# Decoder layer on one core: VectorE's five bias dot products moved behind the low parts of A, of the first tile and of the context

## The chip, the cores and the metric

The kernel runs on one core of one Trainium2 chip. The metric is the device time of one execution in microseconds (us); lower is better. Five engines work side by side, each with its own instruction stream in a fixed order: TensorE (PE, with its weight loads shown as PEld), VectorE (DVE), ScalarE (ACT), GpSimd (POOL) and SyncE (SP), which here only starts DMAs. They meet at semaphores.

## The reference, cut to what matters

Two batches of 1024 tokens with 256 channels go through self-attention, cross-attention to 154 context rows, and an expert layer. The change touches what prepares the self-attention:

```python
Q = jnp.einsum('bsd,de->bse', x, Wq) + bq      # x is layer-normed
K = jnp.einsum('bsd,de->bse', x, Wk) + bk
V = jnp.einsum('bsd,de->bse', x, Wv) + bv
scores = jnp.einsum('bqd,bkd->bqk', Q, K) * scale
weights = jax.nn.softmax(scores, axis=-1)
return jnp.einsum('bqk,bkd->bqd', weights, V)
```

The kernel never forms Q and K. It forms A = Wq Wk^T once, and folds the biases in: Wq·bk gives one number per input channel (`wqbk`), Wk·bq another (`cb`), and bq·bk a single number (`qk`). `wqbk` is put beside Wv as two more columns, so that the matmul that makes a tile's V also makes the tile's bias term of the scores.

## The kernel before, in words

The kernel has three stages, each a block of its own; all engines end one before the next starts. The first, which the change is in, prepares everything: it loads x and the weights, makes A, the layer-normed x tiles (transposed), V of each tile, and from the context the folded keys `KW` and values `VW` of the cross-attention. The second loops over 16 tiles of 128 tokens. The third is the expert layer.

Every operand of a matmul is kept as two parts, high and low, and each product takes three matmuls (`product`, lines 460 to 464). So each result goes the same way: PE makes it in PSUM, ACT copies the high part out, DVE subtracts to get the low part, and PE may then use it.

In the first stage the order on PE, ACT and DVE is that of one list, `items`, written out at lines 186 to 202. Its head is: `at0, at1` (transposed Wq and Wk), `am0, am1` (the two halves of A, tiles `Ah` and `Al`), `T0` (transpose of the first x tile, `xhTh` and `xhTl`), `cn0, cn1` (transposed context, `cnTh` and `cnTl`), `T1`, `wq0, wq1` (transposed query weights of the cross-attention, `wqTh` and `wqTl`), `kv0` (first keys, `kTh` and `kTl`), `kv1`, `V0` (V of the first tile), `kv2`, `T2`, `kv3`, `V1` and on.

The names and lines that matter:
- The dot products: five instructions at line 428, all on DVE, each with both inputs in SBUF (`wqr` or `wkr` or `bqb` with `bkb` or `bqb`). They wait for the loads of both biases (`bias_ld`) and count `dots_done`.
- ACT, ahead of `kv0`: it splits the value weights (`split_high(2)`, line 342), waits for all five `dots_done` (line 352), and copies `wqbk` into the high extra columns of `wvh` (line 354, `wcol_hi`). Only then does it take the high parts of `kv0`, `kv1` and `V0`.
- DVE, ahead of its `kv0`: it waits for `wcol_hi` and makes the low extra columns of `wvl` (line 437, two instructions of 128x2, both inputs in SBUF, `wcol_lo`).
- PE, ahead of `V0`: it waits for `wcol_lo` (line 545). `V0` uses `wvh` and `wvl`. Ahead of `kv0` it waits for the low parts of both context units and for two splits of POOL (lines 497 and 498).
- POOL: it normalises the x tiles (`xh`, line 331), two ahead of the transposes, and makes the low parts of big weights (`split_lo`, line 289): of Wv and of the key weights behind the second `xh` (t == 2), of the value weights behind the third (t == 3). The latter waits for ACT's `split_high(2)`.
- `keep_warm` (line 128) is a row of matmuls on ones whose result nobody reads: 32 at the start, 14 ahead of `am0`, 18 ahead of `kv0`, more at the ends of stages.

Of the kernel before, what the change touches and what calls it, by code (L numbers as in the profile page):

```python
# [18 lines left out]
ALU = mybir.AluOpType  # L19
# [43 lines left out]
def build(nc, x, ctx_in, Wq, bq, Wk, bk, Wv, bv, g1, b1, g2, b2, WqX, Wkv, Wout, bout, Wr, br, W1, fb1, W2, fb2, out):  # L63
# [9 lines left out]
    with ExitStack() as whole:  # L73
        def sem(ctx, name):
            return ctx.enter_context(nc.semaphore(name))
# [67 lines left out]
        def low_g(bank, k):  # L143
            return nc.vector.scalar_tensor_tensor(out=GTl[:, k, :], in0=ps[:, bank, k * 2 * P:(k + 1) * 2 * P], scalar=cb[:, k:k + 1],
                                                  in1=GTh[:, k, :].bitcast(F32), op0=ALU.add, op1=ALU.subtract)
# [30 lines left out]
        with ExitStack() as ph:  # L176
# [4 lines left out]
            Q = {n: sem(ph, "a_" + n) for n in names}  # L181
# [24 lines left out]
            def pieces(q):  # L206

                bank = ps[:, 4 + number[q] % 4, :]
                kind, j = q[0], q[1]
                if kind == "at":  # L210
                    return bank.rearrange("p (e d) -> p e d", e=KB), (aqh, akh)[j][:], (aql, akl)[j][:]
                if kind == "wq":
                    return bank.rearrange("p (j d) -> p j d", j=2), wqTh[:, 2 * j:2 * j + 2, :], wqTl[:, 2 * j:2 * j + 2, :]
                if kind == "am":
                    return bank[:, 0:D], Ah[:, j, :], Al[:, j, :]
                if kind == "cn":
                    return cnf[:, j, :], cnTh[:, j, :], cnTl[:, j, :]
                if kind == "kv":
                    hi, lo = (kTh, kTl) if j < 4 else (vTh, vTl)
                    return bank[:, 0:B * M], hi[:, j % 4, :], lo[:, j % 4, :]  # L220
                if kind == "kw":
                    _, k, h = q
                    hi, lo = (w[:].rearrange("p (b k h m) -> p b k h m", b=B, k=KB, h=H)[:, :, k, h, :] for w in (KWh, KWl))
                    return bank[:, 0:B * M].rearrange("p (b m) -> p b m", b=B), hi, lo
                if kind == "vw":
                    o = q[1] * NBLK + VWG[q[2]][0]
                    hi, lo = (w[:].rearrange("p (n d) -> p n d", d=D)[:, o:o + 3:2, :] for w in (VWh, VWl))
                    return bank.rearrange("p (n d) -> p n d", n=2), hi, lo
                o = (j * NBLK + H) * D
                return bank[0:RK, :], VWh[0:RK, o:o + 2 * D], VWl[0:RK, o:o + 2 * D]  # L230
# [149 lines left out]
            @block.vector  # L380
            def _(dve):
                v = nc.vector

                def x_stats(tiles):
                    for t in tiles:
                        c = t // 4
                        if t % 4 == 0:
                            dve.wait_ge(x_in[c], 16)
                        v.bn_stats(xst[:, t, :], xr3[:, t, :]).then_inc(Q["xstat"], 1)
                        if t % 4 == 3:  # L390
                            for i in range(4 * c, t + 1):
                                dve.wait_ge(Q["xstat"], 4 * c + i + 1)
                                v.bn_aggr(xmv[:, i, :], xst[:, i, :]).then_inc(Q["xstat"], 1)
                            dve.wait_ge(Q["xstat"], 8 * c + 8)
                            v.tensor_scalar(xmv[:, 4 * c:t + 1, 1], xmv[:, 4 * c:t + 1, 1], EPS, None, ALU.add).then_inc(Q["xvar"], 1)
                            v.tensor_scalar(xnm[:, 4 * c:t + 1], xmv[:, 4 * c:t + 1, 0], -1.0, None, ALU.mult).then_inc(Q["xvar"], 1)

                def unit_low(q):
                    dve.wait_ge(Q["unit_hi"], number[q] + 1)
                    if q[0] == "g":  # L400
                        for k in range(KB):
                            last = low_g(4 + number[q] % 4, k)
                        last.then_inc(Q["unit_lo"], 1)
                        return
                    src, hi, lo = pieces(q)
                    v.tensor_tensor(lo, src, hi.bitcast(F32), ALU.subtract).then_inc(Q["unit_lo"], 1)

                dve.wait_ge(Q["ctx_ld"], 16)
                for a in range(4):
                    v.bn_stats(cst[:, a, :], ctx_n[:, a, :]).then_inc(Q["cstat"], 1)  # L410
                for a in range(4):
                    dve.wait_ge(Q["cstat"], 4 + a)
                    v.bn_aggr(cmv[:, a, :], cst[:, a, :]).then_inc(Q["cstat"], 1)
                dve.wait_ge(Q["cstat"], 8)
                v.tensor_scalar(cmv[:, :, 1], cmv[:, :, 1], EPS, None, ALU.add).then_inc(Q["cvar"], 1)
                x_stats(range(4))
                unit_low(("at", 0))
                unit_low(("at", 1))
                dve.wait_ge(Q["crstd"], 1)
                for a in range(4):  # L420
                    v.tensor_scalar(ctx_n[:, a, :], ctx_n[:, a, :], cmv[:, a, 0:1], crs[:, a:a + 1],
                                    ALU.subtract, ALU.mult).then_inc(Q["cz"], 1)

                dve.wait_ge(Q["bias_ld"], 32)
                for n, (w, bias, to) in enumerate(((wqr[:, 0, :], bkb, wqbk[:, 0:1]), (wqr[:, 1, :], bkb, wqbk[:, 1:2]),
                                                   (wkr[:, 0, :], bqb, cb[:, 0:1]), (wkr[:, 1, :], bqb, cb[:, 1:2]),
                                                   (bqb[:], bkb, qk[:]))):
                    v.tensor_tensor_reduce(prod[:, n, :], w, bias[:], 1.0, 0.0, ALU.mult, ALU.add, to).then_inc(Q["dots_done"], 1)
                dve.wait_ge(Q["dots_done"], 5)
                for q in items:  # L430
                    kind, t = q[0], q[1]
                    if kind == "at":
                        continue
                    if q == ("kv", 0):
                        dve.wait_ge(Q["wcol_hi"], 2)
                        for k in range(KB):
                            v.tensor_tensor(wvl[:, k, D:D + 2], wqbk[:, k:k + 1].broadcast_to([P, 2]), wvh[:, k, D:D + 2].bitcast(F32),
                                            ALU.subtract).then_inc(Q["wcol_lo"], 1)
                    if q == ("T", 1):
                        x_stats((4, 5))  # L440
                    if q == ("V", 0):
                        x_stats((6, 7))
                    if kind == "T" and 2 <= t < T - 6:
                        x_stats((t + 6,))
                    if kind == "T":
                        dve.wait_ge(Q["xt_hi"], t + 1)
                        b, o = t // TB, (t % TB) * P
                        hi, lo = (w[:].rearrange("p (b k n) -> p b k n", b=B, k=KB)[:, b, :, o:o + P] for w in (xhTh, xhTl))
                        v.tensor_tensor(lo, ps[:, t % 2, 0:D].rearrange("p (k n) -> p k n", k=KB), hi.bitcast(F32), ALU.subtract).then_inc(Q["xt_lo"], 1)
                    elif kind == "V":  # L450
                        dve.wait_ge(Q["v_hi"], t + 1)
                        c = slice(t * D, (t + 1) * D)
                        v.tensor_tensor(Vl[:, c], ps[:, 2 + t % 2, 0:D], Vh[:, c].bitcast(F32), ALU.subtract)
                        v.tensor_tensor(u[:, t:t + 1], ps[:, 2 + t % 2, D:D + 1], qk[:], ALU.add).then_inc(Q["v_lo"], 1)
                    else:
                        unit_low(q)
# [101 lines left out]
        with ExitStack() as ph:  # L558
# [41 lines left out]
            Q = {n: sem(ph, n) for n in names}  # L600
# [997 lines left out]
```

## Time and profile before

| what | value |
|---|---|
| median of 3 runs | 405.66 us |
| lowest and highest | 405.04 and 409.76 us |
| profiled execution, first to last instruction (span) | 402.6 us |
| median less that span | 3.06 us |
| PE busy | 366.3 us, 91% |
| DVE busy | 300.5 us, 75% |
| ACT busy | 195.6 us, 49% |
| POOL busy | 181.6 us, 45% |

The profile comes from one execution, and shows its span and no other time of it, so a change inside the span is worked out in the span's microseconds and added to the median. The first stage ends at about 68 us.

### The profile page before, as it was taken

To read this page: it belongs to the slowest core of one execution; us is meant where nothing else is said; L and a number is where in the kernel's file an instruction comes from.
4 is the path that set the end of the run, shared out by engine and by line. 5 is a ranking of instruction groups with operands and counts; after the bars stand their busy time and mean duration, and the time that the engine had idled before them with its cause. 6 is when DMAs were issued, how large, how long until landed. Compare 5 with 4: busy or idle time off the path is not lost. (4 is left out here: it accounts for less than half of the span.)

```text
span 402.6 us, 8802 instructions
## 1 busy us (share of the span) xinstructions
PE 366.3 (91%) x2697; PEld 336.9 (84%) x2697; DVE 300.5 (75%) x937; ACT 195.6 (49%) x594; POOL 181.6 (45%) x227
## 2 busy tenths in 40 slices
PE   6799997898999999999999999999999977558991
PEld 6687787786999999999999999999999876458991
DVE  4989764446767787977978878778798887734884
ACT  2756653235445543545346444464355719106950
POOL 2978550025145162461632615426245786410365
PEclk9999999899999999999999999999999999869997
DMA  7906000100000000000000019400000000006111
GB/s 175 363 31 204 10 2 9 34 0 2 0 2 13 20 25 15 14 13 26 13 13 13 13 49 350 176 10 18 13 5 15 18 5 13 19 21 214 46 62 39
DMA packets 19097, 20.95 MB, mean 52 GB/s; under 512 B 2698, under 2 KB 17453, under 8 KB 18943
## 3 DMA queue, kind: packets, MB, share of 16 engines
q1 hardware_dynamic: 16447, 16.64, 13.1%
q0 software_dynamic: 1536, 2.90, 2.1%
q10 hardware_dynamic: 1088, 1.07, 0.8%
q8 instruction: 15, 0.25, 0.3%
q14 instruction: 11, 0.09, 0.1%
HBM read 13.48 MB, written 8.45 MB: 54 GB/s over the span
## 5 line engine op out<-in xcount | busy, mean ns | idle before, releaser
L947 ACT ACTIVATE P<-ps,sm 128x154 f32<-128x154 f32 x120 | 44.9, 399 | 42.6 <-DVE sm L1169 42.6
L1052 POOL TENSOR_TENSOR sm<-sm,mhalf 128x1 f32<-128x1 f32 x16 | 8.8, 551 | 111.8 <-DVE sm L1207 111.8
L970 ACT ACTIVATE Pr<-ps,sm 128x1024 f32<-128x1024 f32 x16 | 17.9, 1116 | 63.5 <-DVE sm L1242 63.5
L720 PE MATMUL ps<-VWh,P2Th 128*128 (+3 forms) x150 | 43.1, 288 | 0.8 <-DVE P2Tl L1139 0.8
L720 PE MATMUL ps<-VWh,P2Tl 128*128 (+3 forms) x150 | 42.4, 283 | 0.0
L720 PE MATMUL ps<-VWl,P2Th 128*128 (+3 forms) x150 | 42.2, 282 | 0.0
L720 PE MATMUL ps<-Vh,PTh 128*128 (+1 forms) x128 | 37.4, 292 | 1.0 <-DVE PTl L1128 1.0
L720 PE MATMUL ps<-Vh,PTl 128*128 (+1 forms) x128 | 36.2, 283 | 0.0
L720 PE MATMUL ps<-Vl,PTh 128*128 (+1 forms) x128 | 36.1, 282 | 0.0
L720 PE MATMUL ps<-KWh,xnTh 128*128 (+2 forms) x96 | 34.8, 363 | 0.3 <-DVE xnTl L1266 0.3
L720 PE MATMUL ps<-KWl,xnTh 128*128 (+2 forms) x96 | 33.5, 349 | 0.0
L720 PE MATMUL ps<-KWh,xnTl 128*128 (+2 forms) x96 | 33.5, 349 | 0.0
L1067 POOL TENSOR_TENSOR P<-P,sm 128x512 f32<-128x512 f32 x30 | 30.6, 1042 | 0.0
L720 PEld LDWEIGHTS ps<-VWh,P2Th 128*128 128x128 f32 (+1 forms) x150 | 28.4, 189 | 1.5 <-issue 1.0
L720 PEld LDWEIGHTS ps<-VWl,P2Th 128*128 128x128 f32 (+1 forms) x150 | 28.3, 189 | 0.6
L720 PE MATMUL ps<-xhTh,GTh 128*128 (+1 forms) x64 | 26.8, 418 | 2.1 <-PEq L176 2.1
L720 PEld LDWEIGHTS ps<-VWh,P2Tl 128*128 128x128 f32 (+1 forms) x150 | 28.3, 189 | 0.0
L1166 DVE TENSOR_REDUCE sm<-ps 128x3 f32<-128x462 f32 (+1 forms) x48 | 27.8, 578 | 0.1
L1571 POOL DMA_INDIRECT out_rows<-res,rec x16 | 16.3, 1019 | 24.8 <-DVE res L1548 22.1
L947 ACT ACTIVATION_READ_ACCUMULATOR P<-ps,sm 128x1 f32 x120 | 25.9, 216 | 0.0
L1139 DVE TENSOR_TENSOR P2Tl<-ps,P2Th 128x512 fp32r<-128x512 f32 (+1 forms) x45 | 25.7, 586 | 0.1
L720 PE MATMUL ps<-xhTh,GTl 128*128 (+1 forms) x64 | 25.7, 402 | 0.0
(256 smaller groups left out, 1227.4 us busy)
## 6 DMA issues: line engine op xcount, KB each, us to landing
slots<-init SPq DMA_DIRECT2D x16, 130.0 KB, 2.5
xr<-in_x SPq DMA_DIRECT2D x4, 512.0 KB, 8.8
W1raw<-in_L_ffn_W SPq DMA_DIRECT2D x2, 1024.0 KB, 8.5
W2raw<-in_L_ffn_W SPq DMA_DIRECT2D x2, 1024.0 KB, 10.8
out_rows<-rec SPq DMA_DIRECT2D x14, 128.0 KB, 1.7
rec<-slots SPq DMA_DIRECT2D x4, 260.0 KB, 5.7
rec<-slots ACTq DMA_DIRECT2D x4, 260.0 KB, 5.6
wkv<-in_L_xattn_Wkv SPq DMA_DIRECT2D x2, 512.0 KB, 7.8
```

The source lines that it names most:

```text
L720: return nc.tensor.matmul(o, a, b, start=first, stop=last)
L947: last = a(p2_of(t)[0][:, n * M:(n + 1) * M], bank(5 + g)[:, o:o + M], ACT.Exp, bias=nb2[:, n:n + 1], scale=P2SC, accum_out=ss2[:, n:n + 1])
L970: a(Pr[:], BIG[:, o:o + S], ACT.Exp, bias=nb, scale=PSC, accum_out=ssum).then_inc(Q["p_done"], 1)
L1052: g.tensor_tensor(r1, v1, mhalf[:, 0:1], ALU.pow).then_inc(Q["r1_done"], 1)
L1067: g.tensor_tensor(p3[:, h, 0:P], p3[:, h, 0:P], r3d[:, h, :].broadcast_to([P, H // 2, P]), ALU.mult).then_inc(Q["p2_done"], 1)
L1139: v.tensor_tensor(p2l[0:rows, c], bank(g)[0:rows, 0:n], p2h[0:rows, c].bitcast(F32), ALU.subtract).then_inc(Q["t2_lo"], 1)
L1166: v.tensor_reduce(mx2[:, h0:h1], bank(5 + g)[:, 0:(h1 - h0) * M].rearrange("p (h m) -> p h m", m=M), AX, ALU.max).then_inc(Q["max2"], 1)
L1571: g.indirect_dma_start(out=OUT, out_offset=bass.IndirectOffsetOnAxis(ap=tok, axis=0), in_=res[e % 2][:, i, :], in_offset=None, bounds_chec ...
```

## The change

The five dot products leave their place behind the normalised context (`ctx_n`, line 421) and go to the place of `T1` in DVE's list, so that the low parts of `am0`, `am1`, `T0`, `cn0` and `cn1` stand ahead of them. DVE's own wait for the five moves along. Nothing is added or removed, and PE, ACT, POOL and SP keep their instructions and their waits.

```diff
-                dve.wait_ge(Q["bias_ld"], 32)
-                for n, (w, bias, to) in enumerate(((wqr[:, 0, :], bkb, wqbk[:, 0:1]), (wqr[:, 1, :], bkb, wqbk[:, 1:2]),
-                                                   (wkr[:, 0, :], bqb, cb[:, 0:1]), (wkr[:, 1, :], bqb, cb[:, 1:2]),
-                                                   (bqb[:], bkb, qk[:]))):
-                    v.tensor_tensor_reduce(prod[:, n, :], w, bias[:], 1.0, 0.0, ALU.mult, ALU.add, to).then_inc(Q["dots_done"], 1)
-                dve.wait_ge(Q["dots_done"], 5)
                 for q in items:
...
                     if q == ("T", 1):
+                        dve.wait_ge(Q["bias_ld"], 32)
+                        for n, (w, bias, to) in enumerate(((wqr[:, 0, :], bkb, wqbk[:, 0:1]), (wqr[:, 1, :], bkb, wqbk[:, 1:2]),
+                                                           (wkr[:, 0, :], bqb, cb[:, 0:1]), (wkr[:, 1, :], bqb, cb[:, 1:2]),
+                                                           (bqb[:], bkb, qk[:]))):
+                            v.tensor_tensor_reduce(prod[:, n, :], w, bias[:], 1.0, 0.0, ALU.mult, ALU.add, to).then_inc(Q["dots_done"], 1)
+                        dve.wait_ge(Q["dots_done"], 5)
                         x_stats((4, 5))
```

On DVE, from the last two dot products to the low extra columns, this stood in a row before (in brackets the semaphores that the row waits for; `x2` is two alike):

```order
L428 ISA prod,cb<-wkr,bqb 128x256
L428 ISA cb 128x1
L428 ISA prod,qk<-bqb,bkb 128x256
L428 ISA qk 128x1
L406 TENSOR_TENSOR Al<-ps,Ah 128x256 [waits a_unit_hi,a_dots_done]
L406 TENSOR_TENSOR Al<-ps,Ah 128x256 [waits a_unit_hi]
L449 TENSOR_TENSOR xhTl<-ps,xhTh 128x2x128 [waits a_xt_hi]
L406 TENSOR_TENSOR cnTl<-cnf,cnTh 128x308 [waits a_unit_hi] x2
L389 BN_STATS xst<-xr 128x6 [waits x_in1]
L389 BN_STATS xst<-xr 128x6
L449 TENSOR_TENSOR xhTl<-ps,xhTh 128x2x128 [waits a_xt_hi]
L406 TENSOR_TENSOR wqTl<-ps,wqTh 128x512 [waits a_unit_hi] x2
```

Now, on the same engine, the stretch from the last two dot products to the low parts of the first keys reads:

```order
L438 ISA prod,cb<-wkr,bqb 128x256
L438 ISA cb 128x1
L438 ISA prod,qk<-bqb,bkb 128x256
L438 ISA qk 128x1
L389 BN_STATS xst<-xr 128x6 [waits x_in1,a_dots_done]
L389 BN_STATS xst<-xr 128x6
L449 TENSOR_TENSOR xhTl<-ps,xhTh 128x2x128 [waits a_xt_hi]
L406 TENSOR_TENSOR wqTl<-ps,wqTh 128x512 [waits a_unit_hi] x2
L431 TENSOR_TENSOR wvl<-wqbk,wvh 128x2 [waits a_wcol_hi]
L431 TENSOR_TENSOR wvl<-wqbk,wvh 128x2
L406 TENSOR_TENSOR kTl<-ps,kTh 128x308 [waits a_unit_hi] x2
```

The five subtractions that stood behind the dot products now stand ahead of them, and only the statistics, `xhTl` of `T1` and `wqTl` are left between the dot products and the low extra columns that PE's `V0` waits for.

On ACT, whose order is the same before and now, the row that waits for the dot products has these around it, from the split of the key weights on:

```order
L342 ACTIVATE wkvh<-wkv 128x2x512 [waits a_wk2_ld]
L369 ACTIVATE cnf<-ps,g2c 128x308 [waits a_g2_ld,a_unit_mm]
L378 ACTIVATE cnTh<-cnf 128x308 [waits a_cn_aff]
L369 ACTIVATE cnf<-ps,g2c 128x308 [waits a_g2_ld,a_unit_mm]
L378 ACTIVATE cnTh<-cnf 128x308 [waits a_cn_aff]
L361 ACTIVATE xhTh<-ps 128x2x128 [waits a_xt_mm]
L378 ACTIVATE wqTh<-ps 128x512 [waits a_unit_mm] x2
L342 ACTIVATE wkvh<-wkv 128x2x512 [waits a_wv2_ld]
L354 ACTIVATE wvh<-wqbk 128x2 [waits a_dots_done]
L354 ACTIVATE wvh<-wqbk 128x2
L378 ACTIVATE kTh<-ps 128x308 [waits a_unit_mm] x2
```

Nothing moved here; the wait for `dots_done` now stands for instructions that DVE reaches later.

## Rows read from the trace of the kernel before

**Rows 1.** The page: busy time, share of the span, instructions.
```profile
PE 366.3 (91%) x2697; PEld 336.9 (84%) x2697; DVE 300.5 (75%) x937; ACT 195.6 (49%) x594; POOL 181.6 (45%) x227
```
**Rows 2.** Windows: start:end, length; busy time per engine; granted clock, DMA share, GB/s.
```profile
24.00:66.70 42.70, 42.69 (x273) 34.79 (x271) 32.57 (x96) 25.76 (x61) 24.64 (x33) 1.00 0.15 51
66.70:68.80 2.10, 0.04 (x2) 0.04 (x1) 0.69 (x1) 0.60 (x1) 0.05 (x1) 1.00 0.00 0
...
69.60:72.60 3.00, 3.00 (x8) 2.30 (x7) 0.00 (x0) 0.00 (x0) 0.00 (x0) 0.50 0.45 127
```
**Rows 3.** Timeline of PE: start, us, what; in brackets idle before and its end.
```profile
15.28 1.09 PE L483 MATMUL ps<-ident,wqx 128*128 128x128 f32 x8 [1.63 <-DVE Al L406]
16.21 1.17 PE L128 MATMUL ps<-ones 128*128 128x128 bf16 x18
17.82 0.38 PE L462 MATMUL ps<-cnTh,wkvh 128*128 128x308 f32 x1 [0.44 <-DVE cnTl L406]
...
19.45 0.30 PE L464 MATMUL ps<-cnTh,wkvl 128*128 128x308 f32 x1
21.13 0.36 PE L462 MATMUL ps<-wvh,xhTh 128*128 128x258 f32 x1 [1.38 <-DVE wvl L437]
```
**Rows 4.** Timeline of DVE, dot products to low extra columns.
```profile
11.79 0.40 DVE L428 CUSTOM_DVE_ANT_0 prod<-wqr,bkb 128x256 f32<-128x256 f32 x1
...
12.47 0.41 DVE L428 CUSTOM_DVE_ANT_0 prod<-wkr,bqb 128x256 f32<-128x256 f32 x1
...
12.82 0.61 DVE L428 CUSTOM_DVE_ANT_0 prod<-wkr,bqb 128x256 f32<-128x256 f32 x1
...
13.37 1.39 DVE L428 CUSTOM_DVE_ANT_0 prod<-bqb,bkb 128x256 f32<-128x256 f32 x1
...
15.80 1.91 DVE L406 TENSOR_TENSOR cnTl<-cnf,cnTh 128x308 fp32r<-128x308 f32 x2
17.63 0.74 DVE L389 BATCH_NORM_STATS2 xst<-xr 128x6 f32<-128x256 f32 x2
18.30 0.40 DVE L449 TENSOR_TENSOR xhTl<-ps,xhTh 128x256 fp32r<-128x256 f32 x1
18.62 1.27 DVE L406 TENSOR_TENSOR wqTl<-ps,wqTh 128x512 fp32r<-128x512 f32 x2
19.82 1.16 DVE L437 TENSOR_TENSOR wvl<-wqbk,wvh 128x2 fp32r<-128x2 f32 x2
```
**Rows 5.** Lines 437 and 406: ns min/median/max of one, first and last start.
```profile
L437 DVE TENSOR_TENSOR wvl<-wqbk,wvh x2: 146/620/1093, 19.8 to 20.8; 128x2 fp32r<-128x2 f32 x2
...
L406 DVE TENSOR_TENSOR cnTl<-cnf,cnTh x2: 467/992/1518, 15.8 to 17.2; 128x308 fp32r<-128x308 f32 x2
```
**Rows 6.** Timeline of POOL, second x tile to the split of the value weights.
```profile
11.73 1.44 POOL L331 TENSOR_SCALAR xh<-xr,xnm,xrs 128x256 f32<-128x256 f32 x1
13.13 1.34 POOL L289 TENSOR_TENSOR wvl<-wv,wvh 128x512 fp32r<-128x512 f32 x1
...
14.44 2.55 POOL L289 TENSOR_TENSOR wkvl<-wkv,wkvh 128x1024 fp32r<-128x1024 f32 x1
16.97 1.08 POOL L331 TENSOR_SCALAR xh<-xr,xnm,xrs 128x256 f32<-128x256 f32 x1
18.52 2.36 POOL L289 TENSOR_TENSOR wkvl<-wkv,wkvh 128x1024 fp32r<-128x1024 f32 x1 [0.47 <-ACT wkvh L342]
20.88 0.55 POOL L331 TENSOR_SCALAR xh<-xr,xnm,xrs 128x256 f32<-128x256 f32 x1
```
**Rows 7.** Timeline of ACT, split of the key weights to split of the values.
```profile
13.21 1.06 ACT L342 ACTIVATE wkvh<-wkv 128x1024 fp32r<-128x1024 f32 x1
...
14.80 0.46 ACT L378 ACTIVATE cnTh<-cnf 128x308 fp32r<-128x308 f32 x1
...
15.79 0.46 ACT L378 ACTIVATE cnTh<-cnf 128x308 fp32r<-128x308 f32 x1
...
17.38 1.07 ACT L342 ACTIVATE wkvh<-wkv 128x1024 fp32r<-128x1024 f32 x1
```
**Rows 8.** Timeline of PE, one more row of keep-warm matmuls, end of stage two.
```profile
355.09 4.43 PE L128 MATMUL ps<-ones 128*128 128x128 bf16 x40
```

## Prediction

> **What bounds the kernel now.** I read the page first: PE is busy 91% of the span, DVE 75% [rows 1]. Then the windows of the stage that the change is in. From 24.0 to 66.7 us PE is busy 42.69 of 42.70 us [rows 2], so from there the stage ends when PE has worked off its list, and a later start of that run is a later end of the stage; the next stage waits for it. So I looked for the last place ahead of that run where PE waits, in PE's timeline. It idles three times after 13.6 us: 1.63 us ahead of the transposes of the query weights, until `Al`; 0.44 us ahead of `kv0`, until `cnTl`; and 1.38 us ahead of `V0`, until `wvl` [rows 3]. The last one decides, because nothing behind it waits: V0 at 21.13 sets the end of the stage.
>
> What does `wvl` wait for? DVE comes to it at 19.82 and is done with both at 20.91, but one of the two takes 1093 ns and the other 146 [rows 4, 5]. The long one ends when POOL's split of the value weights ends, at 18.52 + 2.36 = 20.88 [rows 6]. This is a pattern: the first `cnTl` takes 1518 ns, the second 467 [rows 5], and POOL's split of the key weights ends at 16.99 [rows 6]; the fifth dot product takes 1.39 us where the first and third take 0.40 and 0.41 [rows 4], and it lies under POOL's 13.13 to 14.47 [rows 6]. All three DVE instructions have both inputs in SBUF. The ones that read PSUM (`wqTl`, under POOL's second big split) run on at 0.6 us each [rows 4].
>
> **The change, part by part.** (1) The dot products leave 11.79 to 14.76. Their hole frees the lows of A and T0: `Al` is made at about 12.4 to 13.4, where its high parts are, so PE's first idle of 1.63 us shrinks. This is worth nothing in itself, since PE has a later wait.
>
> (2) POOL gains a little. Its second `xh` takes 1.44 us beside the dot products and 0.55 elsewhere [rows 6], so the Wv split comes earlier and the key split starts when ACT has its high part, at 13.21 + 1.06 = 14.27 [rows 7], not 14.44. With 2.36 us, as the second big split has, it ends at 16.65, not 16.99: 0.34 us earlier.
>
> (3) `cnTl`: the high parts are there at 15.26 and 16.25 [rows 7], so DVE still sits under the key split, until 16.65, and the two end 0.34 us earlier, about 17.3 (before, the next instruction began at 17.63 [rows 4]). `kv0` starts some 0.3 us earlier. That gain is lost too: V0 waits longer.
>
> (4) The dot products start at 17.3. A free one comes every 0.34 us (11.79, 12.47 and 12.82 are the first, third and fourth [rows 4]): four take 1.4 us, five 1.7. POOL's third `xh` wants in as well, as its second did in the fourth dot product before, which took 0.61 instead of 0.41 [rows 4]: 0.2 us. So four are through at 18.9. POOL's value split is released by ACT at 17.38 + 1.07 = 18.45 [rows 7], before the fifth starts. ACT's place in time does not change: from 13.21 it works without a pause. I take it that the fifth meets the split as it met the Wv split before, and waits for its end: POOL starts at 18.5 to 19.0, ends at 20.9 to 21.4, and the fifth ends 0.3 us behind, at 21.4 (21.2 to 21.7). If two are caught, 0.35 us more.
>
> (5) Behind them DVE still has what it had between 17.63 and 19.82: statistics, `xhTl`, `wqTl` = 2.19 us [rows 4]. Then the two low extra columns. The long one is no longer caught, since the split is over: 2 x about 0.15 us in place of 1.16 [rows 5, 4]. From 19.82 + 1.16 = 20.98 to V0's 21.13 there are 0.15 us of semaphore. So V0 starts at 21.4 + 2.19 + 0.3 + 0.15 = 24.0: **2.9 us later** (bounds 2.6 and 3.5). ACT makes the high columns and `kTh` while DVE does the 2.19 us; it is not last. Behind V0 the queues of DVE and ACT (`kTl`, `Vl`, the statistics that POOL's next `xh` need) stand to PE as they did before, only all 2.9 us later, and none of them had PE waiting.
>
> (6) PE now idles from the end of kv1, about 19.4, to 24.0: 4.6 us in place of 1.38. What its clock does then must be bounded from rows. After the 2 us without work at 66.7 to 68.8 the granted clock fell to 0.50 (1.2 GHz of 2.4) and stood there from 69.6 to 72.6, under a PE that was busy all the time [rows 2]. Forty keep-warm matmuls at 355.09 take 4.43 us, 0.111 each, where eighteen at 16.21 take 1.17, 0.065 each [rows 8, 3]: there a PE that had idled worked for 4.4 us at the lower level. Idles of 1.63 and 1.38 us had no such fall behind them [rows 3]. The new one is over twice the one that had, so I take the fall. Lower bound 0, upper 4.4 us at the lower level; the likely 3.0 to 4.4. A stretch there loses 1 - 0.065/0.111 = 0.41 to 0.5 of itself: 1.3 to 2.1 us; **1.6 us** taken.
>
> Sum: 2.9 + 1.6 = 4.5 us. The span 402.6 becomes 407.1; on the median, 405.66 + 4.5 = **410.2 us**. That is 1.1%, under the 2% that a measurement of this kernel can tell from no change.
>
> A rule of the Trainium skill bears on (4). "SBUF — State Buffer", section "Who interferes with whom", says that a VectorE instruction with two SBUF inputs contends with a GpSimd instruction that reads SBUF, and that the one which starts first holds the shared ports for its whole instruction. The stretched `cnTl` and fifth dot product agree. But POOL's `xh` stood from 11.73 for 1.44 us while three dot products passed at 0.40 to 0.41 [rows 4, 6]: the later comers passed. By the rule alone the split, asked for at 18.45, would stop whichever dot product came next, which is my case; by the passing row they could all slip through, which is the second rival.
>
> **The rivals.** *Late, but the clock holds.* The delay of (5) without (6): 405.66 + 2.9 = 408.6. For it: the granted clock reads 1.00 in all of the stage before, and the 18 keep-warm matmuls and two keys stand just ahead of the idle. Against it: rows 2 show the fall after 2 us.
>
> *All five slip through ahead of the split.* For it: `xh` was passed by three. Then the dots end at 17.3 + 1.7 + 0.2 = 19.2, POOL's split runs 19.2 to 21.6, DVE comes to the low columns at 21.4, V0 starts at 21.9: +0.8, 406.5. The idle of 2.5 us may bring the clock down as well: +1.4, 407.9.
>
> *Not slower.* It would take V0 at 21.13 again: all five through and the low columns not caught, or a PE list that has slack behind V0 to catch up in. Against it: ACT frees the split at 18.45 whatever DVE does, and PE has 0.01 us idle in 42.7. 405.7.
>
> *Slower by over 2%.* One mechanism: the clock stays at its lower level after the 4.6 us idle far into the keys and values. To reach 413.8 it must cost 8.1 - 2.9 = 5.2 us, some 11 to 12 us at the lower level, from 24 to beyond 35. For it: nothing longer than 4.4 us under full work is in the rows. 414 or more. Faster by over 2% has no mechanism: all of PE's idle from 13.6 to 21.1 is 3.45 us [rows 3].
>
> **How the numbers follow.** Forecast (late and lower clock, 410.2) 0.55; late with the clock holding (408.6) 0.15; all slip through (406.5 to 407.9) 0.20; not slower 0.04; over 2% slower 0.05; the rest, 0.01, faster. The range takes in the slip-through and the clock rival from 406.4 up, and at the top 405.66 + 3.5 + 2.1 = 411.3 and the 1 to 2 us by which runs of one kernel lie apart here: to 412.8. Within 2% are all cases but two: 0.94.
>
> **What would show it.** In the profile after: `Al` made at about 12.4 to 13.4; the fifth dot product (or the fourth) stretched to 2 us or more, ending with POOL's value split at about 21; ACT idle from 18.45 to about 21.4 until the dot products; both low columns short; V0 at about 24.0; granted clock 0.50 for 3 us or more near 20 to 28; PE's run without idle ending near 71 in place of 66.7. Wrong would be: no dot product above 0.7 us (they slipped through), the clock at 1.00, or V0's delay not found again at the end of the stage.

## The result and the profile after

The changed kernel takes 408.84 us (median of 4 runs, 408.03 to 409.26), the kernel before 405.35 us (median of 4). The ratio is 1.009 with a 95% interval of 1.0057 to 1.0123: slower by 3.5 us between the medians, with the whole interval above 1. The prediction was 410.2 us, 4.5 us slower, with a range of 406.4 to 412.8. The profiled execution took 408.73 us with a span of 406.9 us, 4.3 us more than the span before. In every run that gives both, the time is 1.7 to 2.0 us more than the span, and not the 3.06 of the table of the kernel before. So the profiled execution of the kernel before, with its 402.6, was shorter than the usual one: in the three groups of the experiments the median span of that kernel is 403.3 to 403.8, and that of the changed kernel, in the last of them, 407.1.

The page after has the same instructions and PE a little longer at work (366.3 us before [rows 1]):

```profile
PE 368.7 (91%) x2697; PEld 340.6 (84%) x2697; DVE 301.5 (74%) x937; ACT 195.5 (48%) x594; POOL 180.8 (44%) x227
```

DVE's timeline after, from the context low parts to the low extra columns (start, duration, what; in brackets the idle before and what ended it), as rows 4:

```profile
12.49 0.76 DVE L406 TENSOR_TENSOR Al<-ps,Ah 128x256 fp32r<-128x256 f32 x2 [0.41 <-ACT Ah L378]
...
15.30 2.14 DVE L406 TENSOR_TENSOR cnTl<-cnf,cnTh 128x308 fp32r<-128x308 f32 x2 [1.72 <-ACT cnTh L378]
17.36 0.41 DVE L438 CUSTOM_DVE_ANT_0 prod<-wqr,bkb 128x256 f32<-128x256 f32 x1
...
17.70 0.61 DVE L438 CUSTOM_DVE_ANT_0 prod<-wqr,bkb 128x256 f32<-128x256 f32 x1
...
18.58 2.59 DVE L438 CUSTOM_DVE_ANT_0 prod<-wkr,bqb 128x256 f32<-128x256 f32 x1
...
21.10 0.41 DVE L438 CUSTOM_DVE_ANT_0 prod<-bqb,bkb 128x256 f32<-128x256 f32 x1
...
23.75 0.22 DVE L431 TENSOR_TENSOR wvl<-wqbk,wvh 128x2 fp32r<-128x2 f32 x2
```

The fourth dot product takes 2.59 us and ends 0.3 us behind the split at 18.53 in POOL's timeline (as rows 6):

```profile
16.69 1.34 POOL L331 TENSOR_SCALAR xh<-xr,xnm,xrs 128x256 f32<-128x256 f32 x1
18.53 2.36 POOL L289 TENSOR_TENSOR wkvl<-wkv,wkvh 128x1024 fp32r<-128x1024 f32 x1 [0.49 <-ACT wkvh L342]
```

ACT, in its timeline, has nothing to do from the split of the values to the last dot product, as the bracket of the second line says. This wait is not on the path: the high columns are done at 21.86, and DVE comes to the low ones only at 23.75.

```profile
17.38 1.07 ACT L342 ACTIVATE wkvh<-wkv 128x1024 fp32r<-128x1024 f32 x1
21.56 0.30 ACT L354 ACTIVATE wvh<-wqbk 128x2 fp32r<-128x2 f32 x2 [3.11 <-DVE qk L438]
```

PE's timeline (as rows 3) shows kv0 earlier by 0.28 us, V0 later by 2.98, and behind V0 a matmul of 258 columns every 0.22 us, where in the kernel before it is every 0.12:

```profile
17.54 0.38 PE L462 MATMUL ps<-cnTh,wkvh 128*128 128x308 f32 x1 [0.77 <-DVE cnTl L406]
...
24.11 0.55 PE L462 MATMUL ps<-wvh,xhTh 128*128 128x258 f32 x1 [4.64 <-DVE wvl L431]
...
25.11 0.42 PE L463 MATMUL ps<-wvl,xhTh 128*128 128x258 f32 x1
25.33 0.42 PE L464 MATMUL ps<-wvh,xhTl 128*128 128x258 f32 x1
```

The windows behind it (start:end, length, busy time by engine, then the granted clock, DMA share, GB/s), as rows 2: the clock is at 0.50, that is 1.2 GHz, for 3.1 us, and then PE runs without idle to the end of the stage at 70.9.

```profile
24.10:27.20 3.10, 3.08 (x13) 3.07 (x14) 2.31 (x12) 0.38 (x1) 1.10 (x2) 0.50 0.00 0
27.20:70.90 43.70, 43.70 (x281) 36.03 (x279) 32.90 (x97) 26.38 (x63) 24.49 (x32) 1.00 0.15 50
```

Where the 4.3 us of the span come from can be told from one kind of row in each profile, PE's first matmul of a stage. All in us:

| profile | V0 starts | V0 to stage two | stage two starts | stage two | stage three starts | span |
|---|---|---|---|---|---|---|
| before | 21.13 | 47.66 | 68.79 | 292.63 | 361.42 | 402.6 |
| changed | 24.11 | 49.11 | 73.22 | 291.39 | 364.61 | 406.9 |
| split behind the dots | 21.71 | 47.27 | 68.98 | 292.49 | 361.47 | 403.7 |
| idle filled | 23.55 | 47.65 | 71.20 | 291.03 | 362.23 | 403.2 |
| dots in the hole | 21.04 | 47.64 | 68.68 | 292.61 | 361.29 | 402.6 |
| two stay | 21.15 | 47.63 | 68.78 | 290.94 | 359.72 | 401.6 |
| early columns | 19.42 | 47.56 | 66.98 | 292.55 | 359.53 | 401.7 |
| early and late | 18.95 | 47.54 | 66.49 | 290.98 | 357.47 | 399.9 |
| changed, again | 23.99 | 50.17 | 74.16 | 291.07 | 365.23 | 408.6 |
| early and late, again | 19.95 | 47.55 | 67.50 | 291.04 | 358.54 | 399.9 |

The change costs 2.98 us up to V0 and 1.45 us from there to stage two, 4.43 in all. Stage two gives 1.24 us back: before, the clock fell at its start (69.6 to 72.6 [rows 2]); after the change it reads 1.00 there. Stage three takes 1.1 us more (406.9 - 364.61 against 402.6 - 361.42), and there the clock has a part too: from 361 to 372 us it reads 1.00 before and 0.81 after, and the stage's row of 72 keep-warm matmuls takes 4.19 us before and 5.82 after. 4.43 - 1.24 + 1.11 = 4.3. Stage two takes 290.9 to 291.4 us in six of these profiles and 292.5 to 292.6 in the other four, whatever was changed in stage one, so I put its 1.24 us down to where a clock fall happens to come. That is argued from these profiles; no run was made for it.

### The profile page after: what moved, and what is told of

Same layout as the page of the kernel before. It is cut to its first block and busy times, and to the rows that moved or that the text cites. A ratio compares the mean times of both kernels' runs of the same rounds, so it can differ in the third digit from the quotient of the medians.

```text
span 406.9 us, 8802 instructions
## 1 busy us (share of the span) xinstructions
PE 368.7 (91%) x2697; PEld 340.6 (84%) x2697; DVE 301.5 (74%) x937; ACT 195.5 (48%) x594; POOL 180.8 (44%) x227
## 5 line engine op out<-in xcount | busy, mean ns | idle before, releaser
L720 PEld LDWEIGHTS ps<-Vh,PTh 128*128 128x128 f32 x128 | 24.4, 191 | 1.2 <-DVE PTl L1128 1.2
```

The lines of the kernel that those rows point to most:

```text
L720: return nc.tensor.matmul(o, a, b, start=first, stop=last)
```

## The experiments

All were timed in five rounds beside the kernel before, in three groups, each on one chip. Ratios are to the kernel before of the same group.

### GpSimd's value split behind the dot products

The changed kernel, and on POOL:

```diff
                     if t == 3:
+                        pool.wait_ge(Q["dots_done"], 5)
                         split_lo(2)
```

> The changed kernel with one wait more: GpSimd starts its split of the value weights only when all five dot products are done. Lock theory (the stretched dot product of 2.59 us is one that waited for the split): no dot product over 0.7 us, the five end at about 19.3 instead of 21.5, the split runs from about 19.3 to 21.7, VectorE reaches the low extra columns at about 21.5 and may be caught there for 0.2 us, V0 starts at 21.9 to 22.1 instead of 24.11. TensorE idles 2.6 us, and the clock may fall or not: 406.1 (holds) to 407.5 us (falls). Rival (the cost is the place in VectorE's order, not who works beside it): a dot product stays stretched or V0 stays at 24 or so, 408.8 us.

Measured: 405.41 us, ratio 1.0003 (0.9972 to 1.0033). The timelines of POOL, of DVE and of PE:

```profile
19.13 2.35 POOL L289 TENSOR_TENSOR wkvl<-wkv,wkvh 128x1024 fp32r<-128x1024 f32 x1 [1.40 <-DVE qk L439]
...
18.28 0.41 DVE L439 CUSTOM_DVE_ANT_0 prod<-wkr,bqb 128x256 f32<-128x256 f32 x1
...
18.62 0.41 DVE L439 CUSTOM_DVE_ANT_0 prod<-bqb,bkb 128x256 f32<-128x256 f32 x1
...
21.27 0.30 DVE L432 TENSOR_TENSOR wvl<-wqbk,wvh 128x2 fp32r<-128x2 f32 x2
...
21.71 0.36 PE L463 MATMUL ps<-wvh,xhTh 128*128 128x258 f32 x1 [2.56 <-DVE wvl L432]
```

The fourth dot product is back at 0.41 us; nothing was changed but when POOL's split runs. V0 starts 2.4 us sooner than in the changed kernel (this profile's clock starts some 0.3 us later in the work: ACT's key split is at 12.91, not 13.22; so 2.1 us). So of the 3.0 us by which V0 came late, the company of POOL's split costs 2.1 us, and the place in DVE's order with all that goes with it the other 0.9: DVE reaches the low columns at 21.27, some 1.8 us later than before on the same clock, and the low columns give 0.86 of it back (0.30 us in place of 1.16). A wait that holds an engine back made the kernel faster. The interval lies below that of the changed kernel (1.0057 to 1.0123). The lower expectation, 406.1 us, was 1.002 times before; the interval holds it, and its 1.2 us to either side cannot tell 1.002 from 1. In this profile the clock did not fall behind the idle of 2.56 us, and V0 to stage two took 47.27 us; 0.4 us of the difference to 47.66 is a shorter pause of PE ahead of stage two (1.69 us for 2.06).

### TensorE's idle filled

```diff
                         if t == 0:
+                            keep_warm(66, 3)
                             pe.wait_ge(Q["split_done"], 1)
```

> The changed kernel with 66 keep-warm matmuls (0.065 us each at 2.4 GHz, 4.3 us) in TensorE's idle of 4.64 us ahead of V0. V0 should stay at 24.1. Clock theory: granted clock 1.00 from 24 to 28, V0 to the last matmul of the stage takes 45.3 us as before the change instead of 46.8, and the stage ends 1.5 us sooner: 407.4 us, if nothing changes later. Rival (the lower level is not on the path, since VectorE and ScalarE set the pace behind V0): the stretch stays at 46.8 us and the time at 408.8. Rival (the fill runs at 1.2 GHz and delays V0): V0 after 26, 410 us or more.

Measured: 406.95 us, ratio 1.0057 (1.0025 to 1.0088). PE's timeline (the view begins at 18.8 and shows 65 of the 66), and the window behind V0:

```profile
18.80 3.79 PE L128 MATMUL ps<-ones 128*128 128x128 bf16 x65
23.55 0.36 PE L462 MATMUL ps<-wvh,xhTh 128*128 128x258 f32 x1 [0.95 <-DVE wvl L431]
```
```profile
24.00:27.00 3.00, 3.00 (x25) 3.00 (x24) 2.87 (x15) 1.52 (x4) 1.47 (x2) 1.00 0.00 0
```

The granted clock stays at 1.00, and V0 to stage two takes 47.65 us, as the 47.66 before and not the 49.11 after the change. V0 itself is where it was (0.56 us sooner by this profile's own clock, whose key split on ACT is at 12.63 and not 13.22). Work that nobody reads took 1.46 us off the stage. This is read from one profile against one (against the changed kernel's second, below, it is 2.5). The medians, 408.84 and 406.95, lie 1.9 us apart, but in different groups, and the intervals of the two ratios overlap (1.0025 to 1.0088, 1.0057 to 1.0123), so the timing alone does not show the gain; and this profiled execution, 405.15 us, is itself 1.8 us below its kernel's median. By the stage's length, the rival that the lower level is off the path has fallen.

### The dot products in VectorE's hole

The five lines of the changed kernel stand at `("cn", 0)`, one place earlier:

```diff
+                    if q == ("cn", 0):
+                        dve.wait_ge(Q["bias_ld"], 32)
...
                     if q == ("T", 1):
-                        dve.wait_ge(Q["bias_ld"], 32)
...
                         x_stats((4, 5))
```

> The changed kernel with the five dot products one place earlier than now: behind the low parts of A and of the first tile, but ahead of those of the context, where VectorE idles 1.72 us (13.5 to 15.3). GpSimd's split of the key weights runs from 14.35 to 16.7 there. Lock theory: three or four pass (13.5 to 14.7), the rest is caught until 16.7 and ends at 17.1, the context low parts end 0.4 us later than now (about 17.8), kv0 starts at 17.9, VectorE reaches the low extra columns at 20.0 and waits there for the value split until 20.9; V0 at 21.1 as before the change, 405.4 us. Rival (any place behind the low parts of A costs, since ScalarE and the context wait for VectorE): V0 at 22.5 or later, 407 us or more.

Measured: 405.33 us, ratio 1.0011 (0.9981 to 1.0042). DVE's and PE's timelines:

```profile
14.57 2.58 DVE L433 CUSTOM_DVE_ANT_0 prod<-wkr,bqb 128x256 f32<-128x256 f32 x1
...
17.08 0.41 DVE L433 CUSTOM_DVE_ANT_0 prod<-bqb,bkb 128x256 f32<-128x256 f32 x1
...
18.65 0.38 PE L463 MATMUL ps<-cnTh,wkvh 128*128 128x308 f32 x1 [2.02 <-DVE cnTl L406]
...
21.04 0.36 PE L463 MATMUL ps<-wvh,xhTh 128*128 128x258 f32 x1 [0.46 <-DVE wvl L438]
```

Again the fourth is stretched, to the same 2.58 us, by the other big split (of the keys). Here it costs nothing, for two reasons. The first `cnTl` waited for the end of that very split before the change too. And the 0.8 us by which kv0 is still late (18.65 against 17.82; I had expected 17.9), since the fifth dot product and both `cnTl` stand behind the split, are made up ahead of V0: DVE reaches the low columns at 20.66 in place of 19.82, and there it had waited for the value split until 20.88. V0 is at 21.04, where it was. The same stretch of 2.6 us is worth 0 at this place and 2.1 us one place later.

### Two dot products stay

The changed kernel, with the two for `wqbk` at the old place, and on ACT:

```diff
-                        act.wait_ge(Q["dots_done"], 5)
+                        act.wait_ge(Q["dots_done"], 2)
```

> The changed kernel, but the two dot products that make wqbk stand where all five stood before, ScalarE waits for these two alone, and three (cb, cb, qk) stand at the new place. Path theory: ScalarE makes the high columns at 18.45 as before; the three run from 17.4 to 18.6, in front of GpSimd's value split (18.5); behind them 2.19 us of other work bring VectorE to the low columns at 20.8 to 20.9, where the split ends; V0 at 21.1 to 21.4, 405.3 to 405.7 us. If the third of the three is caught by the split, V0 is at 23.7 or so and the time at 407 to 408.5: then it is not ScalarE's wait but VectorE's stall that costs, for these three are waited for by nobody.

Measured: 405.62 us, ratio 1.0022 (0.9989 to 1.0055). DVE's and PE's timelines:

```profile
12.47 1.40 DVE L428 CUSTOM_DVE_ANT_0 prod<-wqr,bkb 128x256 f32<-128x256 f32 x1
...
17.60 0.60 DVE L442 CUSTOM_DVE_ANT_0 prod<-wkr,bqb 128x256 f32<-128x256 f32 x1
...
18.14 0.41 DVE L442 CUSTOM_DVE_ANT_0 prod<-bqb,bkb 128x256 f32<-128x256 f32 x1
...
21.15 0.36 PE L466 MATMUL ps<-wvh,xhTh 128*128 128x258 f32 x1 [1.78 <-DVE wvl L436]
```

Three dot products behind the context fit ahead of the split at 18.43, and V0 is at 21.15. So three that are not caught cost nothing there: they bring DVE to the low columns at 20.78, just when the split ends (20.80). With five the first experiment left 0.9 us, so a free dot product costs nothing only as long as this wait hides it. The run does not tell ACT's wait from DVE's stall, since neither occurred; the changed kernel's own rows do (high columns done at 21.86, low ones begun at 23.75): it is the stall.

### Early columns

The kernel before, with the high columns moved ahead of ACT's `split_high(1)`, behind a wait for two dot products, and the low columns at DVE's `("cn", 0)`:

```diff
                     if q == ("cn", 0):
+                        act.wait_ge(Q["dots_done"], 2)
+                        for k in range(KB):
+                            a(wvh[:, k, D:D + 2], wqbk[:, k:k + 1].broadcast_to([P, 2]), ACT.Copy).then_inc(Q["wcol_hi"], 1)
                         split_high(1)
...
-                    if q == ("kv", 0):
+                    if q == ("cn", 0):
                         dve.wait_ge(Q["wcol_hi"], 2)
```

> The kernel before the change, with the extra columns of Wv made early: ScalarE waits for two dot products and makes the high columns ahead of its split of the key weights (about 13.3), VectorE makes the low ones ahead of the low parts of the context. If the wait for the low columns alone holds V0 back in the kernel before, V0 starts when kv1 ends. The low columns are caught by the key split (until about 17.0), where the context low parts wait anyway, and add 0.3 us: kv0 at 18.1, V0 at 20.0, 1.1 us sooner than before: 404.2 us. Rival (something else, the first tile's low part or the queues, also holds V0): V0 at 21, 405.3 us.

Measured: 404.26 us, ratio 0.9966 (0.9937 to 0.9994). DVE's and PE's timelines:

```profile
15.49 1.27 DVE L437 TENSOR_TENSOR wvl<-wqbk,wvh 128x2 fp32r<-128x2 f32 x2
...
19.28 0.30 PE L464 MATMUL ps<-cnTh,wkvl 128*128 128x308 f32 x1
19.42 0.28 PE L462 MATMUL ps<-wvh,xhTh 128*128 128x258 f32 x1
```

V0 follows kv1 without idle, 1.7 us sooner than before. About 0.3 us of this is the profile's clock (DVE's first dot product stands at 11.47 and not 11.79); the rest is the idle of 1.38 us [rows 3]. So the wait for the low columns alone held V0 back in the kernel before, as the prediction read it.

### Early columns, and the other three late

As above, with only the two for `wqbk` at the old place (`[:2]`), and behind the statistics of tiles 6 and 7:

```diff
                     if q == ("V", 0):
                         x_stats((6, 7))
+                        for n, (w, bias, to) in list(enumerate(((wqr[:, 0, :], bkb, wqbk[:, 0:1]), (wqr[:, 1, :], bkb, wqbk[:, 1:2]),
+                                                                (wkr[:, 0, :], bqb, cb[:, 0:1]), (wkr[:, 1, :], bqb, cb[:, 1:2]),
+                                                                (bqb[:], bkb, qk[:]))))[2:]:
+                            v.tensor_tensor_reduce(prod[:, n, :], w, bias[:], 1.0, 0.0, ALU.mult, ALU.add, to).then_inc(Q["dots_done"], 1)
+                        dve.wait_ge(Q["dots_done"], 5)
```

> As the run with early columns, but only the two dot products that make wqbk stay at the old place, and the other three stand behind the statistics of tiles 6 and 7, ahead of V0's low part. The low parts of A end at 13.2, the low columns at 13.9 outside of any GpSimd split, kv0 starts at 17.6, V0 at 19.5, 1.6 us sooner than before the change: 403.7 us. The three late ones run from about 22 in a gap of GpSimd's and cost VectorE 1.1 us in a stretch where TensorE never waited for it; rival: that stretch has no slack and TensorE idles behind V0, 404.7 us or more.

Measured: 401.84 us, ratio 0.9892 (0.9857 to 0.9927), from 6 runs. DVE's timeline:

```profile
13.29 0.21 DVE L436 TENSOR_TENSOR wvl<-wqbk,wvh 128x2 fp32r<-128x2 f32 x2
...
21.25 0.42 DVE L445 CUSTOM_DVE_ANT_0 prod<-wkr,bqb 128x256 f32<-128x256 f32 x1
```

V0 starts at 18.95, and from 17.2 to 64.1 PE is busy 46.89 of 46.90 us, so the three late ones cost nothing. Stage two starts 2.3 us sooner than before, 1.9 with the profiles' clocks set to ACT's key split (12.85 and 13.21), 2.1 with DVE's first dot product (11.60 and 11.79). The measured 3.7 us is more than stage one gives; hence the last two runs.

### The changed kernel and the best version, again

> The changed kernel again, to be timed on one chip beside the kernel before and the best version. The stage-one account (V0 3.0 us later, 1.5 us at the lower clock, 4.4 us in all) says about 1.011 times before if stages two and three take the same on average; the first timing said 1.009. If the profile of before had a clock fall at the start of stage two that is usual for it and unusual for the changed kernel, 1.006 to 1.008.

> The version with early columns and late cb and qk again. By stage one alone (stage two starts 2.0 us sooner than before, measured from the first ScalarE split) 0.995 times before. The first timing said 0.989, 1.7 us more than stage one gives, which would be one clock fall less in stage two on average. If it comes out at 0.995 the rest was chance; if at 0.989 again, it was not.

Measured: the changed kernel 408.98 us, ratio 1.0088 (1.0056 to 1.0119); the best version 403.93 us, ratio 0.9965 (0.9936 to 0.9994). The first is the 1.009 of the first timing again, against new runs of the kernel before. The second is within its interval what stage one alone gives (0.995), and the surplus of the first timing did not come again. The best version is faster than before by 0.3% in one timing and 1.1% in the other; both intervals lie below 1, but they do not meet each other (0.9857 to 0.9927, 0.9936 to 0.9994). So from one group to another the ratio of one kernel moves by more than its interval says, and a gain of 0.3%, as that of the early columns alone, is not safe from one group. The windows of the changed kernel's second profile show the clock's part once more, longer this time: 0.50 through 24 to 29 us, and V0 to stage two takes 50.17 us, 2.5 more than before, where the first profile had 1.45.

```profile
24.00:27.00 3.00, 3.00 (x13) 2.97 (x14) 2.29 (x12) 0.38 (x1) 1.03 (x2) 0.50 0.00 0
27.00:28.00 1.00, 1.00 (x6) 1.00 (x5) 0.34 (x1) 0.81 (x2) 1.00 (x2) 0.50 0.00 0
28.00:29.00 1.00, 1.00 (x6) 1.00 (x5) 0.79 (x3) 0.01 (x1) 1.00 (x2) 0.50 0.00 0
```

PE's timeline of the best version's second profile shows a fall at another place, under the keep-warm matmuls ahead of kv0: 18 in 2.13 us where rows 3 have 1.17. V0 comes 1.0 us later than in its first profile, 0.6 of it by the clock (kv0 to V0 takes 2.37 us in place of 1.79):

```profile
15.69 2.13 PE L128 MATMUL ps<-ones 128*128 128x128 bf16 x18
```

## Why the prediction was right, point by point

- **What bounds.** V0's wait for the low columns sets the end of the stage: shown. With the columns early, V0 starts 1.7 us sooner and stage two 1.8 (66.98 against 68.79).
- **(1) to (3), the freed hole.** `Al` came at 12.49 (said: 12.4), POOL's key split started at 14.35 (14.27), kv0 at 17.54 (0.28 us sooner; said 0.3). None of it was worth anything, as said. One thing in it was wrong: PE's first idle was to shrink from 1.63 us with `Al`, but it is still 1.50, now until the load of `wqx` arrives.

```profile
14.70 1.07 PE L483 MATMUL ps<-ident,wqx 128*128 128x128 f32 x8 [1.50 <-DMA wqx<-in_L_xattn_Wq]
```

- **(4), the catch.** Said: four dot products through, the fifth caught, the last ends at 21.4. Measured: three through, the *fourth* caught (18.58, 2.59 us), the fifth behind it, end at 21.5. The split did not start when the fourth was over, as I had it, but at 18.53, just ahead of the fourth. That one more was held back cost little, since the wait ends with POOL's split however many stand behind it: 0.35 us was the price named, and the start of the split 0.2 us ahead of the middle of my bounds (18.5 to 19.0) took over half of it back. To that extent the 21.4 was luck. Holding the split back takes the whole stretch away (first experiment): shown.
- **(5), from the dot products to V0.** 2.19 us of other work and the low columns no longer caught, 0.22 us for both (said 0.3): V0 at 24.11 against 24.0. The delay was 2.98 us for 2.9.
- **(6), the clock.** Said: it falls, at a price of 1.6 us (1.3 to 2.1). Measured: 3.1 us at 0.50, 1.45 us lost in one profile, 2.5 in the other; with the idle filled the 1.45 are not lost: shown, in one profile. Worked out exactly, the bounds of the likely case were 1.2 and 2.2 and not 1.3 and 2.1 (3.0 x 0.41 and 4.4 x 0.5). The upper one was too low either way: the lower level lasted over 5 us in the second profile, longer than the 4.4 us of rows 8.
- **The sum.** 4.43 us at the start of stage two, said 4.5. The median moved by 3.5 (3.9 in the second timing), 0.6 to 1.0 less. The two profiles lie 4.3 us apart, close to the sum. What is less in the medians is mostly the kernel before: its profiled execution was shorter than the usual one by 0.7 us or more (402.6 against a median span of 403.3 to 403.8), that of the changed kernel by 0.2 (406.9, 407.1). What the usual execution loses and this one did not, no profile shows. The term that I did not have is stages two and three: I took them as unchanged, and from one profile to the next stage two moves by 1.7 us (290.94 to 292.63) and stage three by 2.4 (41.0 in the run with the idle filled, 43.4 in the changed kernel again). In the changed kernel's two profiles stage two is shorter than before (291.39 and 291.07, before 292.63) and stage three longer (42.3 and 43.4, before 41.2). Whether either is so on average stays open.
- **The Trainium skill's rule against the passing row.** The Trainium skill, "SBUF — State Buffer", section "Who interferes with whom", gives the shared ports to whichever instruction issues first. In this change the rule gave the better account of what happened (the dot product that met a big split was held until the split's end, in the changed kernel and in the runs with the idle filled and with the dot products in the hole); the row of three dot products that passed a waiting `xh` [rows 4, 6] had tempted me to a second rival with 0.20. The rule does not account for that row. It came again: in the changed kernel `xh` stood from 16.69 for 1.34 us in place of 0.55, and in the first experiment from 16.40 for 1.33, and in both a dot product begun in that time still took 0.41 us. Why `xh` is passed and the big splits are not stays open.

## What to carry to other kernels

Before moving work on one engine, list what the other engine that it can collide with does at the new place: here five dot products of 0.35 us cost 2.98 us in one place and nothing 4 us earlier, and what the stretched one cost depended on whether what came behind it had to wait anyway. Then ask what an idle of the matmul engine does to its clock, and consider filling a gap that cannot be closed: here it was one of 4.64 us, and 1.5 us of the stage. And where the last wait ahead of a long solid stretch of work is for something tiny (two columns), make that thing early: with the wait for `wvl` gone, V0 started 1.4 us sooner than in the kernel before, and 1.7 by the profiles' clocks.

## What the runs showed that I had not expected

- The length of a clock fall is not fixed: behind the same 4.64 us idle of the same program it cost 1.45 us in one profile and 2.5 us in another. Behind an idle of 2.56 us it did not come at all in the one profile there is. Ahead of stage two PE idles for 1.69 to 2.06 us in all ten profiles; the fall came right behind it in two (before, dots in the hole), and not in the other eight. And in the best version's second profile one began behind an idle of 1.59 us, where my prediction had counted 1.63 as safe. So the length of an idle alone does not say whether a fall follows; behind 4.64 us it did both times.
- Stage two takes either 290.9 to 291.4 or 292.5 to 292.6 us. In the four profiles of the longer kind the granted clock falls once early in the stage (from 70 to 75 us it averages 0.71 before and 0.72 with the dot products in the hole; from 94 to 100 us 0.87 with the split behind the dots and 0.72 with early columns); in the six of the shorter kind it reads 1.00 from 70 to 120 us. So executions of one program may well lie 1.5 us apart for this alone, though no program was profiled in both kinds (the changed kernel and the best version were of the short kind both times); those of the kernel before spread over 4 us and more (402.61 to 407.15 in the last group), and differences of less than half a per cent needed the profile's table rather than the medians.
